# Message sums in PSUM in sorted order, with one VectorE comparison for four one-hots

**Profile.** One profiled execution on the slowest core, in us unless ns is written; L12 is line 12 of the kernel. 1 busy time (PEld: TensorE's weight loads), 2 busy tenths in 40 slices (PEclk: granted clock), 3 DMA queues, 4 the chain that ended last, 5 costly groups with the idle time before them and its releaser, 6 DMA issues. The chain is left out here.

```text
span 1513.0 us, 26085 instructions
## 1 busy us (share of the span) xinstructions
PE 1328.7 (88%) x6803; PEld 762.3 (50%) x6804; DVE 1200.7 (79%) x2421; ACT 1040.3 (69%) x2535; POOL 779.9 (52%) x859
## 2 busy tenths in 40 slices
PE   6999967999999999999948999999999655999975
PEld 2455534555555555555524555554555333777753
DVE  8998876999999999999978989898998976122116
ACT  5555416888888888888849888787888572555541
POOL 1201045666666666666376666666666221466541
PEclk9999978999999999999968999999999866999997
DMA  9233258888888888898555887777777136334477
GB/s 241 84 121 144 114 200 255 274 253 265 281 276 271 287 266 288 259 295 271 186 167 176 279 272 246 221 218 213 214 228 214 32 139 233 116 132 132 132 247 292
DMA packets 141717, 322.74 MB, mean 213 GB/s; under 512 B 30163, under 2 KB 46279, under 8 KB 141595
## 3 DMA queue, kind: packets, MB, share of 16 engines
q0 software_dynamic: 62816, 212.87, 45.0%
q1 hardware_dynamic: 74524, 103.15, 20.4%
q10 hardware_dynamic: 4256, 5.24, 1.0%
HBM read 255.27 MB, written 65.93 MB: 212 GB/s over the span
## 5 line engine op out<-in xcount | busy, mean ns | idle before, releaser
L1297 PE MATMUL m_ps<-msg,hot 128*128 128x512 f32 x672 | 370.6, 643 | 30.7 <-DVE msg L1226 14.2
L1128 POOL DMA_INDIRECT rows<-he_d,target x234 | 240.9, 1030 | 134.4 <-issue 73.4
L925 PE MATMUL gs_ps<-room,hot_t 128*128 x1008 | 276.5, 384 | 7.4 <-DVE hot_t L785 4.1
L1001 ACT ACTIVATE rows<-rows,raw_a 128x512 f32<-128x512 f32 x336 | 273.6, 814 | 11.2
L999 ACT ACTIVATE rows<-d_ps 128x512 f32<-128x512 f32 x336 | 196.0, 583 | 98.4 <-PE d_ps L938 47.9
L1233 DVE TENSOR_TENSOR room<-m_ps,room 128x512 f32 x336 | 229.4, 683 | 39.2 <-PE m_ps L1297 38.3
L796 DVE TENSOR_TENSOR rows<-rows 128x512 f32<-128x512 f32 x336 | 229.4, 683 | 10.0 <-ACT rows L1001 5.7
L1299 PEld LDWEIGHTS den_ps<-room,hot 128*128 128x128 f32 x672 | 129.5, 193 | 164.3 <-issue 164.3
L764 POOL DMA_INDIRECT x_sb<-table_d,target x150 | 151.1, 1007 | 95.7 <-PE d_ps L938 64.6
L1226 DVE TENSOR_TENSOR msg<-rows,room 128x384 f32<-128x384 f32 x336 | 183.2, 546 | 0.0
L1154 ACT ACTIVATE msg<-rows,room 128x64 f32<-128x64 f32 x672 | 168.3, 333 | 3.1 <-PEq L1929 3.1
(11 more groups left out here) (338 smaller groups left out, 2110.1 us busy)
## 6 DMA issues: line engine op xcount, KB each, us to landing
rows<-early_d SPq DMA_DIRECT2D x84, 256.0 KB
early_d<-x_sb SPq DMA_DIRECT2D x51, 256.0 KB
x_sb<-local_d SPq DMA_DIRECT2D x84, 128.0 KB
early_d<-rows SPq DMA_DIRECT2D x33, 256.0 KB
table_d<-rows POOLq DMA_DIRECT2D x10, 520.0 KB, 3.3
both_d<-rows POOLq DMA_DIRECT2D x10, 520.0 KB, 4.2
he_d<-he SPq DMA_DIRECT2D x20, 256.0 KB, 2.0
both_d<-he SPq DMA_DIRECT2D x20, 256.0 KB, 2.3
```

The costliest lines, as they stand in the source:

```text
L925: pe.matmul(gs_ps[:, use(n, t) % 3, :], h, hrs[:, bass.ds(blk, 1), piece, :].rearrange("p a f -> p (a f)"), start=(piece == 0), stop=(piec ...
L1001: act.activation(uv[:, j, c, :], ab[:, j, c, :], ACT.Identity, bias=raw[:, 0, c:c + 1], scale=raw[:, 1, c:c + 1]).then_inc(ur, 1)
L1128: pool.indirect_dma_start(g[:, r, t, :, :, :].rearrange("p c h d -> p (c h d)"), None, he_d, bass.IndirectOffsetOnAxis(ap=k["target"][:, q ...
L1297: pe.matmul(m_ps[:, i % BK, :], hot[:, r, t, :], msg[:, r, t, :, :, :].rearrange("p c h d -> p (c h d)"), start=True, stop=True).then_inc( ...
```

**Starting point.**

| what | value |
|---|---|
| time, median of 3 | 1440.43 us (1440.06 to 1442.58) |
| span of the profiled execution | 1513.0 us |
| PE busy, whole span | 1328.7 us (88%) |
| DVE busy | 1200.7 us (79%) |
| ACT busy | 1040.3 us (69%) |
| POOL busy | 779.9 us (52%) |
| VectorE's additions to the accumulator (L1233) | 229.4 us, 336 times |
| ScalarE's one-hots (L1145 and L1149) | 105.3 + 74.0 us, 332 times each |

**Computes.**

```python
out_x = x + gat(layernorm(x))            # x: (2500, 512)
ex = exp(alpha_t - m[src])               # one value for each edge and head
denom = segment_sum(ex, src)[src]
att = ex / (denom + 1e-16)
msg = att[:, :, None] * h_e[:, dst]      # (40000, 8, 64)
out = segment_sum(msg, src)              # (2500, 512)
```

**Patch.** The groups are taken in sorted order, from the last to the first, so that all tiles of a block follow each other. PSUM holds two slots of two banks; block after block gets a slot in turn. Each tile's product accumulates in its block's slot, in two matmuls of 260 columns: 4 heads of 64 columns, each followed by a column that holds the attention weight itself, so that the sums of the weights come out with the messages. ScalarE waits for a block's last tile, at a count computed at the start of the stage, copies the slot to the accumulator and clears it. VectorE multiplies all 512 columns of every tile, makes the four one-hots of a group in one comparison, and copies the group's weights into the message rows. TensorE waits for the slot by a register's value. ScalarE's one-hots and multiplications, VectorE's additions, the product for the weights and the clearing of the accumulator are gone.

```diff
-MSG_ORDER = [(TG - 1 - n // STRIPS, n % STRIPS) for n in range(G)]
+SLOTS = 2
+HW = D + 1
 
 
 def message_tile(n):
 
-    tg, strip = MSG_ORDER[n]
-    return (strip * TG + tg) * GT
+    return (G - 1 - n) * GT
...
-            pool.wait_ge(gathered, GT * G)
-            pool.memset(k["acc"], 0.0).then_inc(cleared, 1)
...
-        msg = s.sb("msg", [P, RING, GT, CH, 2, D])
-        off = s.sb("off", [P, RING, GT, P])
+        msg = s.sb("msg", [P, RING, GT * HEADS * HW])
+        msgs = msg[:, :, :].rearrange("p r (t c h w) -> p r t c h w", t=GT, c=CH, h=2)
+        halves = msg[:, :, :].rearrange("p r (t j w) -> p r t j w", t=GT, j=2)
...
+        not_before = s.sb("tiles_not_before", [P, Q])
+        through = s.sb("tiles_through", [P, 1])
+        through_i = s.sb("tiles_through_i", [1, P], I32)
+        turn_i = s.sb("block_turn_i", [1, Q], I32)
+        none = s.sb("no_sums", [P, 1])
...
-        m_ps = s.ps("m_ps", [P, BK, F])
+        xt = msg[:, 0:2, 0:CH * GB * P].rearrange("p r (c n) -> p r c n", c=CH)
+        m_ps = s.ps("m_ps", [P, SLOTS, 2, F])
+        t_ps = s.ps("t_ps2", [P, 2, F])
...
+        slot_of = lambda o: (o + 1) % SLOTS
...
-                for n in range(G):
-                    tg, strip = order[n]
-                    r, q = n % RING, first_tile(n)
-                    if n >= RING:
-                        act.wait_ge(den_done, GT * (n - RING + 1))
-                    for t in range(GT if n >= 1 else 0):
-                        act.activation(off[:, r, t, :], k["iota"][:, :], ACT.Abs, bias=k["local"][:, q + t:q + t + 1],
-                                       scale=-1.0).then_inc(offs, 1)
-                    for t in range(GT if n >= 1 else 0):
-                        act.wait_ge(offs, GT * (n - 1) + t + 1)
-                        act.activation(hot[:, r, t, :], off[:, r, t, :], ACT.Relu, bias=1.0, scale=-1.0).then_inc(hots, 1)
-                    act.wait_ge(got[n % ROWS], rows_landed(n))
-                    act.wait_ge(loaded[n % ROWS], row_loaded(n))
-                    for t in range(GT):
-                        for h in range(2):
-                            last = act.activation(msg[:, r, t, HV, h, :], g[:, n % ROWS, t, HV, h, :], ACT.Copy,
-                                                  scale=att[:, tg * GT + t, HV, strip, h:h + 1])
-                        last.then_inc(made_act, 1)
+                act.wait_ge(ends_ready, 1)
+                for o in range(NB):
+                    end = act.value_load(through_i[0:1, o:o + 1], min_val=1, max_val=Q + 1)
+                    act.wait_ge(summed, end)
+                    sums = m_ps[:, slot_of(o), :, 0:HEADS // 2 * HW]
+                    act.copy(half_of(accs[:, NB - 1 - o, :, :]), sums).then_inc(evacuated, 1)
+                    if o + SLOTS < NB:
+                        act.wait_ge(evacuated, o + 1)
+                        act.copy(sums, none[:, :].unsqueeze(2).to_broadcast([P, 2, HEADS // 2 * HW])).then_inc(freed, 1)
...
-                dve.memset(den_ps[:, :], 0.0).then_inc(clear, 1)
-                for t in range(GT):
-                    q = first_tile(0) + t
-                    dve.tensor_scalar(hot[:, 0, t, :], k["iota"][:, :], k["local"][:, q:q + 1], None,
-                                      ALU.is_equal).then_inc(first_hots, 1)
-                for n in range(G + 1):
-                    r = n % RING
-                    if n >= 1:
-                        blocks = blocks_of(n - 1, mybir.EngineType.DVE)
-                    if n < G:
-                        tg, strip = order[n]
-                        dve.wait_ge(got[n % ROWS], rows_landed(n))
-                        dve.wait_ge(loaded[n % ROWS], row_loaded(n))
-                        if n >= RING:
-                            dve.wait_ge(summed, GT * (n - RING + 1))
-                    for t in range(GT):
-                        if n < G:
-                            weight = att[:, tg * GT + t, 0:HV, strip, :]
-                            dve.tensor_tensor(msg[:, r, t, 0:HV, :, :], g[:, n % ROWS, t, 0:HV, :, :], bcast(weight, 3, D),
-                                              ALU.mult).then_inc(made, 1)
-                        if n >= 1:
-                            i = GT * (n - 1) + t
-                            dve.wait_ge(added, i)
-                            dve.wait_ge(summed, i + 1)
-                            to = accs[:, bass.ds(blocks[t], 1), :].rearrange("p a f -> p (a f)")
-                            dve.tensor_tensor(to, m_ps[:, i % BK, :], to, ALU.add).then_inc(added, 1)
-                dve.wait_ge(added, Q)
-                dve.wait_ge(den_done, Q)
+                for slot in range(SLOTS):
+                    dve.memset(m_ps[:, slot, :, 0:HEADS // 2 * HW], 0.0).then_inc(freed, 1)
+                link(dve.memset(none[:, :], 0.0))
+                link(dve.tensor_scalar(turn_i[:, :], k["tile_block_i"][0:1, :], -1.0, float(NB), ALU.mult, ALU.add))
+                link(dve.tensor_scalar(not_before[:, :], k["tile_block_i"][:, :], k["line"][:, :], float(NB - 1), ALU.add, ALU.is_ge))
+                dve.nop().then_inc(ends_counted, 1)
+                dve.tensor_reduce(through[:, :], not_before[:, :], AX_X, ALU.add).then_inc(ends_counted, 1)
+
+                def weigh(n, t):
+                    r, tg, strip = n % RING, (G - 1 - n) % TG, (G - 1 - n) // TG
+                    weight = att[:, tg * GT + t, :, strip, :]
+                    dve.tensor_tensor(msgs[:, r, t, :, :, 0:D], g[:, n % ROWS, t, :, :, :], bcast(weight, 3, D),
+                                      ALU.mult).then_inc(made, 1)
+
+                for n in range(G):
+                    r, tg, strip = n % RING, (G - 1 - n) % TG, (G - 1 - n) // TG
+                    if n >= RING:
+                        dve.wait_ge(summed, GT * (n - RING + 1) + 1)
+                    q = first_tile(n)
+                    dve.tensor_tensor(hot[:, r, :, :], bcast(k["iota"][:, :], 1, GT), bcast(k["local"][:, q:q + GT], 2, P),
+                                      ALU.is_equal).then_inc(hots, 1)
+                    dve.tensor_copy(msgs[:, r, :, :, :, D], att[:, tg * GT:(tg + 1) * GT, :, strip, :]).then_inc(hots, 1)
+                    dve.wait_ge(got[n % ROWS], rows_landed(n))
+                    dve.wait_ge(loaded[n % ROWS], row_loaded(n))
+                    for t in range(GT - 1, -1, -1):
+                        weigh(n, t)
+                    if n == 0:
+                        dve.wait_ge(ends_turned, 1)
+                        dve.tensor_scalar(through_i[:, :], g_ps[0:1, 0:P // EXPERTS, :].rearrange("p b e -> p (b e)"), 1.0, None,
+                                          ALU.add).then_inc(ends_ready, 1)
+                dve.wait_ge(evacuated, NB)
...
-                pe.wait_ge(clear, 2)
+                pe.wait_ge(ends_counted, 2)
+                pe.transpose(g_ps[0:1, 0:P // EXPERTS, :].rearrange("p b e -> p (b e)"), through[:, :], k["ident"][:, :]).then_inc(ends_turned, 1)
+                pe.nop().then_inc(summed, 1)
                 for n in range(G):
-                    tg, strip = order[n]
-                    r = n % RING
-                    blocks = blocks_of(n, mybir.EngineType.PE)
-                    for t in range(GT):
-                        i = GT * n + t
-                        if i >= BK:
-                            pe.wait_ge(added, i - BK + 1)
-                        if n >= 1:
-                            pe.wait_ge(hots, i - GT + 1)
-                        else:
-                            pe.wait_ge(first_hots, t + 1)
+                    r, q = n % RING, first_tile(n)
+                    _, turn = nc.values_load_multi_w_load_instructions(
+                        turn_i[0:1, q:q + GT], engines=[mybir.EngineType.PE], min_val=1, max_val=NB)
+                    for t in range(GT - 1, -1, -1):
+                        i = GT * n + GT - 1 - t
+                        pe.wait_ge(freed, turn[t])
+                        pe.wait_ge(hots, 2 * (n + 1))
                         pe.wait_ge(made, i + 1)
-                        pe.wait_ge(made_act, i + 1)
-                        pe.matmul(m_ps[:, i % BK, :], hot[:, r, t, :], msg[:, r, t, :, :, :].rearrange("p c h d -> p (c h d)"),
-                                  start=True, stop=True).then_inc(summed, 1)
-                        pe.matmul(den_ps[:, bass.ds(blocks[t] * HEADS, HEADS)], hot[:, r, t, :], att[:, tg * GT + t, :, strip, :],
-                                  start=False, stop=True, skip_group_check=True).then_inc(den_done, 1)
+                        for j in range(2):
+                            last = pe.matmul(m_ps[:, bass.ds(turn[t] & (SLOTS - 1), 1), j, 0:HEADS // 2 * HW].rearrange("p a f -> p (a f)"),
+                                             hot[:, r, t, :], halves[:, r, t, j, :], start=False, stop=True, skip_group_check=True)
+                        last.then_inc(summed, 1)
```

(72 more changed lines are left out.)

**Estimate beforehand.** TensorE was taken as the message stage's only bound: 336 x 1.07 = 360 us plus about 3 of setup, instead of 400. Of at most some 37 us of stalls, 25 were expected to go: 1415 us, range 1396 to 1438.

**Effect.** Run time went down by 1.8%.

| what | before | after |
|---|---|---|
| median time | 1440.81 us (1440.06 to 1442.58) | 1414.74 us (1413.96 to 1416.06) |
| ratio after / before | | 0.9821, 95% interval 0.9808 to 0.9834 |
| span of the profiled execution | 1513.0 us, a second one 1438.8 us | 1412.2 us |

The change takes 26 us off.

What follows compares the result with a forecast made beforehand.

Steps and rivals of the forecast that it cites:

- both engines are full in the steady stretch, so neither alone holds the pace: Message stage before the change: 1.08 us a tile, TensorE's product pitch 1.08 us, VectorE's multiplication and addition 1.07 us together.
- TensorE gains next to nothing, two products of 260 columns at 1.07 us a tile: Message stage, TensorE: 260 columns cost about 0.53 us, from 0.32 us for 128 and about 0.94 for 512.
- TensorE becomes the only bound, 336 x 1.07 = 360 us: Message stage after the change: TensorE alone sets 360 us, plus about 3 us of new setup, instead of 400.
- 4.03 us a group: Message stage, GpSimd: three gathers a group, waits for VectorE left out, close to what TensorE will ask.
- what can go is the stalls above the steady pace, some 37 us, and 25 of them are expected: Message stage: stalls such as VectorE's 38.3 us of waiting for TensorE can go, at most some 37 us; 25 expected.
- The cut of 12 us: Message stage: 25 us expected of at most some 37, as some stalls may be TensorE's issue or absent when timed.
- VectorE falls to 3.1 us a group: Message stage, VectorE: four multiplications of 0.60 us plus about 0.7 us of one-hots, 3.1 us a group instead of 4.3.
- about 3 us of new setup: Message stage: new setup adds about 3 us to TensorE's 360 us.
- The danger of a slower TensorE by register waits and computed addresses: Message stage, TensorE's sequencer: could lift a tile to 1.3 us, 437 us in all, ending near 1475 us; slower 0.11.

**Why the time came out as predicted, and which steps did not hold.**

The forecast was 1415 us and the time is 1414.74, but the sum behind it does not stand, and the closeness is luck. It priced TensorE's gain at nothing, where TensorE needed 0.2 us less for every tile, and took all of its 25 us from stalls that the timed kernel does not have. The two errors cancelled.

**The main cause.** The change took 27.1 us off the message stage, 368.5 us to 341.4. Before, TensorE needed 1.08 us a tile and VectorE 1.07, and each alone would have held the stage there. The change made both faster. Now GpSimd's three gathers for every group of four tiles hold it, at 3.95 us a group in the middle of the stage and 4.12 us as an average. Both halves were needed. With TensorE's product put back to 512 columns and 8 inside the changed kernel, the time was 1445.8 us, nothing gained, though VectorE then had 13 us of every 50 to spare. With only TensorE shortened in the kernel before, by leaving out the 8-column product, it was 1433.8 us, 6.4 us less: VectorE had no idle time left and TensorE waited for its additions.

**Step: both engines are full in the steady stretch, so neither alone holds the pace.** Right, and for the whole stage. The second profile of the kernel before shows TensorE busy in 50.00 and VectorE in 49.8 of 50 us, and the two runs just named show each engine holding the stage when the other is relieved.

**Step: TensorE gains next to nothing, two products of 260 columns at 1.07 us a tile.** This failed. With a gather a group taken off GpSimd, TensorE ran without a gap, and its records followed each other every 0.219 us, 0.88 us a tile. The prediction drew a line through the cost of 128 columns (0.32 us) and 512 (0.94 us), and so charged each product about 0.1 us on top of its columns. But each product is two records, and a record took only 0.002 us more than 2 x 260 columns do at 2.4 GHz, 0.217 us; next to nothing comes on top of the columns. The weight load of each record, 0.19 us, starts with the record before it and is done before its own record starts. In the pair of products before, the records of 8 columns were too short to hide a load: there the loads start 0.11 us apart, one behind the other, and two such steps are the 0.2 us that a tile took beyond its columns. The pair took 1.08 us where 2 x 2 x 520 columns at 2.4 GHz are 0.87. The Trainium skill, "TensorE: Matmul & The Clock Gate", section "Step-by-step: what each phase is for", says that the next weights load while the current matmul runs; the 0.88 us of the gapless run agree. So merging the sum of the weights into the message product took 0.2 us off what TensorE needs for a tile, and this is the half of the change that the prediction had priced at nothing.

**Step: TensorE becomes the only bound, 336 x 1.07 = 360 us.** This failed with it. TensorE needs 336 x 0.876 = 294 us, and the stage took 341. The prediction had priced GpSimd rightly, 4.03 us a group, but put it just behind TensorE's 4.3; as TensorE needs only 3.5 us a group, GpSimd is the bound. With two gathers a group instead of three and the third tile's rows brought by an ordinary transfer of the same bytes, the kernel took 1376.5 us, 38 us less: GpSimd's work on the gathers was the limit, and not the bytes.

**Step: what can go is the stalls above the steady pace, some 37 us, and 25 of them are expected.** This failed too. Those stalls belonged to the first profiled execution. In a second profile the additions took 363 us instead of 400, and the span was 1438.8 us, as the timed runs. The prediction had noted the 73 us between the profiled and the timed kernel and cut its gain for it, but kept the stalls as the source. The cut of 12 us was a guess: the sum took the stage from 400 to 363 us by stalls that were not there, while the true one went from 368.5 to 341.4.

**Step: VectorE falls to 3.1 us a group.** Right: from 770.08 to 773.18 us a group took 3.10 us, one comparison at 0.60 us among it. Most of this is the addition that is gone. The single comparison is worth nothing by itself: four separate comparisons, 0.19 us dearer a group, left the kernel no slower (1410.7 us).

**Step: about 3 us of new setup.** Right: from VectorE's first instruction in the stage to the first product, 1.9 us became 5.2.

**The danger of a slower TensorE by register waits and computed addresses.** It did not come. The gapless 0.88 us a tile were reached with both in place.

**Not foreseen: the first gather of the stage.** It took 16.39 us instead of 0.95. When it began, VectorE had five more groups ready and went through them without a gap, and the gather ended 0.8 us after VectorE's last instruction of that run. With VectorE made to pause before each of five groups, at most 0.4 us each, the gather took 1.36 us and the kernel 1399.0 us, 15.7 us less. So what VectorE did held the gather up. It was not only that VectorE never paused: with four comparisons against a column operand in each group, and no pause either, six gathers took about 3 us each. The Trainium skill, "SBUF — State Buffer", section "SBUF: two separate sides", has VectorE and GpSimd share one pair of ports as an exclusive lock, taken by a VectorE operation with two SBUF inputs against a GpSimd operation that reads SBUF, and says that the loser fully blocks. The 16.39 us agree as far as the gather did not end before VectorE's run did. They don't agree with a wait of one instruction's length, and later gathers of 0.95 us fall into a VectorE as busy. So whether the lock is the cause stays open; no run here shows it.

**What to carry to other kernels.**

Where two engines both fill a stage, a change pays only if it relieves both, and what it pays is set by the third one: price that engine's own issue time, here GpSimd's 1.25 us a gather, before summing up. Fold a matmul of a few columns into its wide neighbour when both use the same weights: here the narrow one cost 0.2 us a tile in weight loads that it could not hide, and next to nothing for its 8 columns. And when the profiled span is far from the timed runs, take the pace of the steady stretch as the state of before, and not the mean over the stage.

**What the runs showed of the hardware.**

- Matmul records of 260 fp32 columns follow each other every 0.219 us at a granted clock of 1.00, with a weight load of 0.19 us hidden behind each; 512 and 8 columns together take 1.08 us a tile, 0.2 us more than their columns, and the weight loads beside the 8 columns start 0.11 us apart.
- In a run where VectorE held the pace and weight loads waited 322 times, TensorE still showed 49.93 busy us of 50.
- A gather issued on GpSimd took 16.38 or 16.39 us beside VectorE's unbroken run of five groups (three of the kernels); six took about 3 us each when four short comparisons stood in each group; it took 1.36 us when VectorE paused before each group.
- With a wait on a register's value and PSUM addresses computed from it in every tile, TensorE's records still followed each other every 0.219 us.
- Four comparisons of 128 columns against a column operand take 0.79 us, one of 512 columns with broadcast operands 0.60 us.
